# Wider distances between the routing steps of a mixture-of-experts block, and expert rows transposed two blocks ahead

**Trace summary.** How to read it: one execution, slowest core, us unless ns; L and a number is a source line. 1 busy time by engine, 2 the same in 40 slices (tenths; PEclk the granted TensorE clock), 3 DMA queues, 4 the chain that set the end, 5 groups by cost and what they waited for, 6 DMA issues and landing times.

```text
span 611.5 us, 12892 instructions
## 1 busy us (share of the span) xinstructions
PE 476.2 (78%) x4081; PEld 351.8 (58%) x4081; DVE 373.7 (61%) x1273; ACT 350.1 (57%) x948; POOL 314.5 (51%) x486
## 2 busy tenths in 40 slices
PE   6999898969789789789757853112998899898872
PEld 5465565645465455455535531101987898897771
DVE  5888888738659659659629752650555455455451
ACT  3565775947648548458446342112677667676670
POOL 3053446445444657558454367773355545555651
PEclk9999999999989989989869885555699979899995
DMA  9645000000000000000000001112112112212200
GB/s 247 113 97 129 2 1 2 2 1 1 1 2 1 15 6 19 15 10 14 14 9 11 15 9 50 40 41 67 46 50 54 51 52 54 62 47 61 57 10 0
DMA packets 36169, 22.58 MB, mean 37 GB/s; under 512 B 13536, under 2 KB 33755, under 8 KB 36104
## 3 DMA queue, kind: packets, MB, share of 16 engines
q1 hardware_dynamic: 30312, 14.77, 10.4%
q0 software_dynamic: 4960, 6.72, 3.3%
q10 hardware_dynamic: 832, 0.28, 0.2%
HBM read 12.94 MB, written 9.27 MB: 36 GB/s over the span
## 4 chain that ended last, share of the span: by engine, by line
PE 46%; DVE 17%; issue 15%; POOL 11%; ACT 7%; DMA 1%; SPq 0%; POOLq 0%; ACTq 0%
PE bank L1478 15%; PE bank L1464 8%; PE bank L1348 5%; PE bank L1321 5%; PE bank L1423 3%; DVE mx L1014 3%; POOL rows_hbm L580 3%; DVE sm L1022 3%; DVE bd L1036 3%; POOL pn L594 2%; PE bank L1453 2%; PE bank L1412 2%; DVE sc L1017 1%; ACT xn L651 1%; POOL vp L552 1%
## 5 line engine op out<-in xcount | busy, mean ns | idle before, releaser
L594 POOL TENSOR_TENSOR pn<-pe_,rs 128x256 f32<-128x256 f32 x128 | 77.3, 624 | 170.3 <-DVE rs L1025 163.5
L616 POOL DMA_INDIRECT out<-zs x91 | 90.6, 996 | 91.3 <-DVE zs L1177 62.8
L741 ACT ACTIVATE pe_<-sc 128x512 f32<-128x512 f32 x64 | 40.4, 632 | 69.6 <-DVE sc L1017 69.6
L1014 DVE TENSOR_REDUCE mx<-bank 128x8 f32<-128x512 f32 x64 | 43.8, 685 | 57.8 <-PE bank L1321 57.3
L1321 PE MATMUL bank<-bd,aa 128*64 128x128 f32 x1024 | 74.5, 291 | 3.3 <-ACT aa L734 3.2
L1174 DVE SCALAR_TENSOR_TENSOR zs<-bank,zs 128x64 f32<-128x64 f32 x91 | 25.6, 282 | 81.3 <-PE bank L1478 59.9
L580 POOL DMA_INDIRECT rows_hbm<-rowb,posu x64 | 64.9, 1015 | 19.0 <-issue 19.0
L1321 PEld LDWEIGHTS bank<-bd,aa 128*64 128x64 f32 x1024 | 58.3, 143 | 21.5 <-issue 9.1
L1423 PE MATMUL bank<-pt,bt 128*128 128x256 f32 x256 | 67.8, 388 | 3.2 <-ACT zs L754 3.2
L805 ACT COPY zs<-bank 128x128 f16<-128x128 f16 x91 | 26.4, 290 | 49.7 <-PE bank L1453 42.0
L1423 PEld LDWEIGHTS bank<-pt,bt 128*128 128x128 f32 x256 | 44.8, 195 | 7.0 <-ACT pt L749 3.4
(11 more groups left out here) (245 smaller groups left out, 1101.9 us busy)
## 6 DMA issues: line engine op xcount, KB each, us to landing
zs<-rows_hbm SPq DMA_DIRECT2D x91, 66.0 KB
wloc<-in_L_conv_w_local SPq DMA_DIRECT2D x2, 1152.0 KB, 7.6
rows_hbm<-zrow SPq DMA_DIRECT2D x1, 1914.0 KB, 14.6
x_sb<-in_x SPq DMA_DIRECT2D x3, 512.0 KB, 10.6
out<-zs POOLq DMA_INDIRECT x91
wloc<-in_L_ffn_W SPq DMA_DIRECT2D x2, 512.0 KB, 6.5
rows_hbm<-rowb,posu POOLq DMA_INDIRECT x64
wrec<-in_w2b SPq DMA_DIRECT2D x1, 520.0 KB, 4.4
```

The costliest lines, as they stand in the source:

```text
L594: ins = nc.gpsimd.tensor_tensor(pn[:, v % 2, :].rearrange("p (a y k c) -> p a k y c", a=PAIRS, k=2, c=WSZ)[:, :, k], pe_[:, v % 2].rearran ...
L616: nc.gpsimd.indirect_dma_start(out=out, out_offset=bass.IndirectOffsetOnAxis(ap=idx_j, axis=0), in_=ob[:, j % LANES], in_offset=None, boun ...
L1014: nc.vector.tensor_reduce(mx[:, v % 2], src, axis=AX.X, op=ALU.max).then_inc(mx_ready, 1)
```

**Starting point.**

| what | value |
|---|---|
| median of 3 runs | 624.51 us (621.6 to 629.86) |
| the profiled execution's own time | 613.57 us, span 611.5 us |
| busy share: TensorE / VectorE / ScalarE / GpSimd | 78% / 61% / 57% / 51% |
| TensorE busy, 60 to 120 us (attention, before any routing) | 56.66 of 60 us, granted clock 1.00 |
| TensorE busy, 120 to 180 / 180 to 240 / 240 to 300 us (attention and routing) | 48.67 / 52.82 / 50.78 of 60 us |
| TensorE busy, 390 to 420 us (last routing) | 2.03 of 30 us, granted clock 0.50 |
| TensorE busy, 450 to 480 / 510 to 540 us (experts) | 25.73 / 26.95 of 30 us, granted clock 1.00 / 0.89 |

**Reference program.**

```python
# x: (32, 16, 16, 64); 8 heads of 32, windows of 8x8; 8 experts, hidden size 256
x = x + _L0_conv_ref(_ln_c(x), ...)   # q, k, v; attention within 8x8 windows; plus a 3x3
                                      # convolution of v; then the output projection
t = _to_tokens(x)                     # 8192 tokens of 64
# _L0_ffn_ref(_ln_t(t), ...):
gate_logits = xf @ Wg + bg
top_w, top_i = jax.lax.top_k(gate_logits, 2)
top_w = jax.nn.softmax(top_w, axis=-1)
for e in range(8):
    h = gelu(xf @ W1[e] + b1[e], approximate=False)
    out = out + w_dense[:, e:e + 1] * (h @ W2[e] + b2[e])
x = t + out
```

**Patch.** It rewrites the slot table, gives the gate and rank words other places in PSUM, and moves some waits with them. In the expert stage TensorE transposes the rows of block j + 2 between the two products, into a ring of three copies, and VectorE copies them out of PSUM where ScalarE did. `LATE` (the first batch that uses another bank and VectorE for its halves) goes from 6 to 5.

```diff
-LATE = NG // 2 - 2
+LATE = NG // 2 - 3
+WINDOWS = 3
-STEADY = dict(norm=(1, 2, 3), halves=(4, 5, 6, 7), low=(6, 8), turned=9, xs=10, gate=10, gate_out=11, logits=11, top=(13, 13),
-              index=(13, 14), classes=(15, 16), tanh=17, weights=18, ranks=18, ranks_out=19, place=21, send=(22, 23, 24, 25, 26, 27, 28, 29))
-PLANS = {b: STEADY for b in range(4)}
-PLANS[4] = dict(... ranks=15, ranks_out=15, place=16, send=(17, 17, 18, 18, 19, 19, 20, 20))
-PLANS[5] = dict(... ranks=10, ranks_out=11, place=11, send=(13, 13, 14, 14, 15, 15, 16, 16))
-PLANS[6] = dict(... ranks=8, ranks_out=8, place=9, send=(9, 9, 10, 10, 11, 11, 12, 12))
+STEADY = dict(norm=(1, 2, 3), halves=(5, 6, 7, 8), low=(6, 8), turned=13, xs=14, gate=17, gate_out=18, logits=20, top=(21, 21),
+              index=(21, 22), classes=(22, 23), tanh=24, weights=25, ranks=25, ranks_out=26, place=29,
+              send=(29, 30, 31, 32, 33, 34, 35, 36))
+PLANS = {b: STEADY for b in range(2)}
+PLANS[2] = dict(STEADY, send=(29, 30, 30, 31, 31, 32, 32, 33))
+PLANS[3] = dict(STEADY, classes=(22, 22), tanh=23, weights=24, ranks=23, ranks_out=23, place=24, send=(25, 25, 26, 26, 27, 27, 28, 28))
+PLANS[4] = dict(... turned=13, xs=14, gate=15, ... ranks=19, ranks_out=19, place=20, send=(20, 20, 21, 21, 22, 22, 23, 23))
+PLANS[5] = dict(... turned=8, xs=8, gate=9, ... ranks=13, ranks_out=14, place=14, send=(15, 15, 15, 16, 16, 16, 17, 17))
+PLANS[6] = dict(... ranks=8, ranks_out=9, place=9, send=(10, 10, 11, 11, 12, 12, 13, 13))
...
-        def rank_bank(b):
-            return attb if b < 4 else turn[X16]
+        def rank_words(b):
+            n = TG * BATCH[b][1] + 1
+            return turn[XT][:, P:P + n * CLS] if b < WINDOWS else turn[X16][:, 0:n * CLS]
...
+            def window_read(g):          # TensorE, before it writes that bank again
+                for b in range(LATE):
+                    if 4 * g - 1 <= stats_slot(b) + PLANS[b]["turned"] <= 4 * g + 2:
+                        wait(pe, xs2_ready, b + 1)
+                    if 4 * g - 1 <= stats_slot(b) + PLANS[b]["gate"] <= 4 * g + 2:
+                        wait(pe, gate_out_ready, b + 1)
+                    if b < WINDOWS and 4 * g - 1 <= stats_slot(b) + PLANS[b]["ranks"] <= 4 * g + 2:
+                        wait(pe, rank_ready, b + 1)
...
             # ScalarE, expert stage
-            rows_t(0)
             for j in range(BLOCKS):
-                if j + 1 < BLOCKS:
-                    rows_t(j + 1)
                 wait(act, ffn2_done, j - 1)
...
             # VectorE, expert stage
+            def rows_t(j):
+                wait(dve, xt3_done, j + 1)
+                wait(dve, hid_done, 2 * (j - 2))
+                nc.vector.tensor_copy(xtt[:, j % 3], half(xtb[j % 2])[:, 0:P]).then_inc(xt3_ready, 1)
+
+            rows_t(0)
+            rows_t(1)
             for j in range(BLOCKS):
+                if j + 2 < BLOCKS:
+                    rows_t(j + 2)
                 combine(j)
...
             # TensorE, expert stage
             rows_t(0)
+            rows_t(1)
             for j in range(BLOCKS + 1):
-                if j + 1 < BLOCKS:
-                    rows_t(j + 1)
                 if j < BLOCKS:
                     ffn1(j)
+                if j + 2 < BLOCKS:
+                    rows_t(j + 2)
                 if j > 0:
                     ffn2(j - 1)
```

More of the change, by code:

```diff
@@ L98 @@
 NB = len(BATCH)
-LATE = NG // 2 - 2
+LATE = NG // 2 - 3
+WINDOWS = 3
 def stats_slot(b):
     return 4 * (BATCH[b][0] + BATCH[b][1] + 1) + 2
-STEADY = dict(norm=(1, 2, 3), halves=(4, 5, 6, 7), low=(6, 8), turned=9, xs=10, gate=10, gate_out=11, logits=11, top=(13, 13),
-              index=(13, 14), classes=(15, 16), tanh=17, weights=18, ranks=18, ranks_out=19, place=21, send=(22, 23, 24, 25, 26, 27, 28, 29))
-PLANS = {b: STEADY for b in range(4)}
-PLANS[4] = dict(norm=(1, 2, 3), halves=(4, 5, 6, 7), low=(6, 8), turned=9, xs=10, gate=10, gate_out=11, logits=11, top=(12, 12),
-                index=(13, 13), classes=(14, 14), tanh=15, weights=15, ranks=15, ranks_out=15, place=16, send=(17, 17, 18, 18, 19, 19, 20, 20))
@@ L113 @@
[L113 to L116, removed]
@@ L117 @@
-PLANS[7] = dict(norm=(1, 1, 1), halves=(2, 2), low=(3,), turned=3, xs=4, gate=4, gate_out=4, logits=4, top=(5,),
-                index=(5,), classes=(5, 5), tanh=5, weights=5, ranks=6, ranks_out=6, place=7, send=(9, 9, 9, 9))
-PLANS[8] = dict(norm=(1, 1, 1), halves=(2, 2), low=(2,), turned=2, xs=3, gate=3, gate_out=3, logits=3, top=(4,),
+STEADY = dict(norm=(1, 2, 3), halves=(5, 6, 7, 8), low=(6, 8), turned=13, xs=14, gate=17, gate_out=18, logits=20, top=(21, 21),
+              index=(21, 22), classes=(22, 23), tanh=24, weights=25, ranks=25, ranks_out=26, place=29,
+              send=(29, 30, 31, 32, 33, 34, 35, 36))
@@ new lines @@
+PLANS = {b: STEADY for b in range(2)}
+PLANS[2] = dict(STEADY, send=(29, 30, 30, 31, 31, 32, 32, 33))
+PLANS[3] = dict(STEADY, classes=(22, 22), tanh=23, weights=24, ranks=23, ranks_out=23, place=24, send=(25, 25, 26, 26, 27, 27, 28, 28))
+PLANS[4] = dict(norm=(1, 2, 3), halves=(5, 6, 7, 8), low=(6, 8), turned=13, xs=14, gate=15, gate_out=15, logits=16, top=(16, 16),
+                index=(17, 17), classes=(18, 18), tanh=19, weights=19, ranks=19, ranks_out=19, place=20, send=(20, 20, 21, 21, 22, 22, 23, 23))
@@ new lines @@
+PLANS[5] = dict(norm=(1, 1, 1), halves=(2, 3, 4, 5), low=(4, 6), turned=8, xs=8, gate=9, gate_out=9, logits=10, top=(10, 11),
+                index=(11, 11), classes=(12, 12), tanh=13, weights=13, ranks=13, ranks_out=14, place=14, send=(15, 15, 15, 16, 16, 16, 17, 17))
+PLANS[6] = dict(norm=(1, 1, 1), halves=(2, 2, 3, 3), low=(3, 4), turned=5, xs=5, gate=6, gate_out=6, logits=6, top=(6, 6),
+                index=(7, 7), classes=(7, 7), tanh=8, weights=8, ranks=8, ranks_out=9, place=9, send=(10, 10, 11, 11, 12, 12, 13, 13))
@@ L120, with parts @@
+PLANS[7] = dict(norm=(1, 1, 1), halves=(2, 2), low=(3,), turned=4, xs=4, gate=5, gate_out=5, logits=5, top=(5,),
+                index=(5,), classes=(6, 6), tanh=6, weights=6, ranks=7, ranks_out=7, place=7, send=(9, 9, 9, 9))
+PLANS[8] = dict(norm=(1, 1, 1), halves=(2, 2), low=(2,), turned=3, xs=3, gate=3, gate_out=3, logits=3, top=(4,),
                 index=(4,), classes=(4, 4), tanh=4, weights=4, ranks=5, ranks_out=5, place=5, send=(6, 6, 6, 6))
+def parts(b, step, g, u):
+    slots = PLANS[b][step]
+    return [k for k, slot in enumerate(slots if isinstance(slots, tuple) else (slots,)) if stats_slot(b) + slot == 4 * g + u]
@@ L123, in due @@
 def due(step, g, u):
[L125 to L129, removed]
+    return [(b, k) for b in range(NB) for k in parts(b, step, g, u)]
 PAIR_OF = list(itertools.combinations(range(E), 2))
@@ L257, in program @@
         xt0 = ob0 + LANES * C
-        xtt = zf[:, xt0:xt0 + P].bitcast(F16).rearrange("p (s n) -> p s n", s=2)
+        xtt = zf[:, xt0:xt0 + 3 * C].bitcast(F16).rearrange("p (s n) -> p s n", s=3)
         af = aa[:].rearrange("p b a t -> p (b a t)")
         hh = af[:, 0:2 * 4 * P].rearrange("p (s q n) -> p s q n", s=2, q=4)
-        wcur = (records(x_sb[:].rearrange("p t c -> p (t c)"), 0, 4) + records(zf, xt0 + P, 2) + records(af, 2 * 4 * P, 3)
+        wcur = (records(x_sb[:].rearrange("p t c -> p (t c)"), 0, 4) + records(zf, xt0 + 3 * C, 2) + records(af, 2 * 4 * P, 3)
                 + records(bd[:].rearrange("p b t k j -> p (b t k j)"), 0, 2) + records(rowb[:].rearrange("p t r -> p (t r)"), 0, 10))
@@ L385, in rt_bank, with gate_words @@
             return turn[XT] if b < LATE else turn[XSWAP]
-        def rank_bank(b):
-            return attb if b < 4 else turn[X16]
+        def gate_words(b):
+            return rt_bank(b)[:, 0:TG * BATCH[b][1] * 2 * E]
+        def rank_words(b):
+            n = TG * BATCH[b][1] + 1
+            return turn[XT][:, P:P + n * CLS] if b < WINDOWS else turn[X16][:, 0:n * CLS]
         hidb = [[banks[0], banks[1]], [banks[5], banks[6]]]
@@ L667, in gate_out @@
                 wait(act, lg_ready, b - 1)
-                nc.scalar.copy(gx[:, b % 2, 0:n], rt_bank(b)[:, 0:n * 2 * E].rearrange("p (t k e) -> p t k e", t=n, k=2)).then_inc(gate_out_ready, 1)
+                nc.scalar.copy(gx[:, b % 2, 0:n], gate_words(b).rearrange("p (t k e) -> p t k e", t=n, k=2)).then_inc(gate_out_ready, 1)
             def gate_tanh(b):
@@ L681, in ranks_out @@
                 wait(act, pos_ready, b)
-                nc.scalar.copy(rk[:, 0:n + 1], rank_bank(b)[:, 0:(n + 1) * CLS].rearrange("p (t k) -> p t k", k=CLS)).then_inc(rank_ready, 1)
+                nc.scalar.copy(rk[:, 0:n + 1], rank_words(b).rearrange("p (t k) -> p t k", k=CLS)).then_inc(rank_ready, 1)
             def conv_weights_out(u):
@@ L708, in body @@
                 for u in range(TG):
[L709 to L715, removed]
                     if real(nxt):
@@ L789, in body @@
                     for b, k in due("gate_out", g, u):
-                        if b >= LATE or u != 1:
```

(59 more changed lines are left out.)

**Forecast.** TensorE was taken to bound the steady groups while losing 37 us to routing waits; -23 (attention) + 5 (sends) - 9 (expert stage) = -27 us, from 624.5 to about 598 us, between 582 and 617.

**Outcome.** The kernel now needs 4.8% less time.

| | before | after |
|---|---|---|
| median of 10 runs each | 624.41 us (611.22 to 632.15) | 596.58 us (581.82 to 604.28) |
| ratio, 95% interval | | 0.952 (0.934 to 0.970) |
| the profiled execution: own time, span | 613.57 us, 611.5 us | 592.15 us, 590.4 us |

Executions of one kernel differ by up to 4% with the clock that TensorE is granted (after: 581.8 us at a mean of 0.904, 604.3 us at 0.859); the ratio compares the executions that this disturbs least, while the medians take all of them. The slowest execution after (604.28 us) is quicker than the quickest before (611.22 us).

A forecast was written before the change was run, and what follows sets the result against it.

The forecast's parts named there:

- the distances in the slot table: Attention: transposes five slots behind the last low half instead of one, gate products three behind the copy instead of none.
- -23 us for attention: Steady groups: some 23 of 37 us of TensorE's waits come back, the rest turns into waits on VectorE and ScalarE.
- +5 us for the sends: Routing tail: 41 instead of 37 GpSimd sends behind batch 6's norm, 1.27 us each, 5 us lost.
- -9 us for the expert stage: Expert stage: of 16 us of TensorE's waits for row copy and gelu, 9 us gained by copying on VectorE.
- TensorE stands in program order behind routing inputs that come late: Steady groups: TensorE waits for routing with later tiles' attention work behind it, 37 us between 120 and 340 us.
- The three waits: TensorE, 120 to 340 us: low halves 17.2 us, copy before gate products 15.6 us, copied ranks before convolution 4.5 us.
- runs a block earlier on VectorE, which has to fit it between: Expert stage: the row copy leaves ScalarE and fits between VectorE's combines and weight copies; 9 us gain counted on.
- the strongest way to slower: Expert stage: VectorE, in order behind combines, delivers rows late, 0.25 us in each of 91 blocks; about 642 us; slower 0.08.
- the small gain in attention: Part of the strongest way to slower: attention gives back only 10 us.

**Why the prediction was right: the waits of attention paid more, the expert stage cost.**

The forecast was 598 us, and 596.58 us were measured. The main cause is the one that was named, the distances in the slot table: with the table alone the kernel took 582.57 us beside 619.29 us. But two of the three terms were off, in opposite directions: -23 us for attention, +5 us for the sends and -9 us for the expert stage were forecast, and the two traces show -43.8, +5.2 and +17.5 us. The total was right because two errors of 20.8 and 26.5 us nearly cancel, which is luck.

**TensorE stands in program order behind routing inputs that come late, and wider distances free it: right.** The kernel before shows it in the timeline of TensorE (start us, us, line, operation, tiles, count, idle time before and what ended it):

```profile
163.32 1.03 PE L1423 MATMUL bank<-pt,bt 128*128 128x256 f32 x4
168.09 0.78 PE L1274 MATMUL bank<-ident,rowb 128*128 128x128 f16 x8 [3.74 <-POOL rowb L569]
168.80 1.98 PE L1321 MATMUL bank<-bd,aa 128*64 128x128 f32 x16
...
175.84 0.36 PE L1284 MATMUL bank<-wg_hl,xs 128*128 128x16 f16 x8 [2.32 <-ACT xs L661]
176.13 1.09 PE L1321 MATMUL bank<-bd,aa 128*64 128x128 f32 x16
```

The row transposes (L1274) hold up the attention products (L1321) behind them for 3.74 us, the gate products (L1284) for 2.32 us. In the trace after, neither wait is left in the steady batches. Put back in the new kernel, the low halves one slot ahead of the transposes cost 10.7 us of wait (612.87 us), the gate products in the slot of the copy 14.7 us (618.12 us), and both together brought the kernel to 622.71 us, where the kernel before took 622.36 us beside it. The first row load of the expert stage, which the clock behind it does not touch, came 10.9, 18.5 and 25.1 us later for them, of 38.7 us that the change had won there. The Trainium skill (PSUM — Partial Sum Buffer, Engine vs sequencer instructions) says that matmuls start and complete in program order; the trace agrees: the products at 168.80 start only behind the transposes at 168.09.

**The size, "some 23 of 37 us come back, the rest turns into waits of attention": too small.** Attention up to batch 6's norm became 43.8 us shorter. The three waits, 37.3 us, are gone, and only 6.4 us of other waits took their place (5.9 us before, 12.3 us after), where 14 us were allowed for: TensorE's idle time fell by 30.9 us. And the step left out the clock: TensorE's busy time for nearly the same work fell by 13.1 us, as the granted clock rose from 0.92 to 0.97. The rows above show what can follow a wait: the 16 products at 168.80, right behind the 3.74 us, took 1.98 us, at the lower of the two levels for the most part, and the same 16 at 176.13 took 1.09 us. The windows around the wait say so too (length; busy us and instructions of PE, PEld, DVE, ACT, POOL; granted clock; share and GB/s of DMA):

```profile
163.40:166.90 3.50, 0.95 (x5) 0.50 (x4) 1.08 (x3) 2.28 (x5) 1.82 (x4) 1.00 0.01 2
166.90:170.30 3.40, 2.21 (x22) 2.02 (x24) 0.00 (x0) 0.00 (x0) 1.13 (x2) 0.72 0.02 5
```

TensorE was busy 0.95 of 3.50 us, and then the clock fell. VectorE and ScalarE did nothing in the second window, so behind this wait they were no hidden bound. The Trainium skill (TensorE: Matmul & The Clock Gate, Part 1) calls the lower clock the default that activity releases; the trace agrees with 1.00, then 0.72 here, but not in the expert stage, where a stretch of 18 us at 0.51 was busy throughout (the last section).

That the waits made the clock fall is argued and not shown. Of the thirteen waits that the prediction named, nine go with a stretch at the lower level and four, of 1.45 to 3.16 us, do not: behind the 2.32 us above, the clock stayed at 1.00. And with both distances put back, 23.2 us of waits returned, the clock up to batch 6's norm was still 0.97, and the first load came 25.1 us later, little more than the waits:

```profile
120.00:341.40 221.40, 188.97 (x1503) 121.51 (x1502) 158.75 (x503) 144.40 (x315) 124.69 (x226) 0.97 0.03 8
```

**More sends behind the attention, 5 us lost: right.** The traces show 37 sends behind the norm of batch 6 before and 41 after, and the tail grew by 5.2 us, 62.2 to 67.4 us, with the sends at 0.97 + 0.30 us each.

**The expert stage, "I count on 9 us" of gain: the wrong sign.** The new stage, in which the copy of the transposed rows went from ScalarE to VectorE and the transposes a block ahead, made the kernel before 20.2 us slower when it came alone (639.50 us beside 619.29 us; 10.7 us between the lowest runs), and without it the new table gave 582.57 instead of 596.58 us. Set against the kernel before as measured beside each, the last pair is 0.941 and 0.955 by the medians, some 9 us, and 0.939 and 0.952 by the ratios, some 8 us with intervals that overlap. So the stage cost time instead of winning it, somewhere from 8 to 20 us. The step that failed is "runs a block earlier on VectorE, which has to fit it between": the transpose is a block earlier, but VectorE's copy stands behind the combine and the weight copies of the block before, and TensorE needs it soon after. The chain of the kernel after shows the sequence (start us, us, what):

```profile
421.31 2.02 PE bank L1481 x8
...
423.36 0.29 DVE zs L1166
...
423.68 0.28 DVE zs L1169
...
424.07 0.34 DVEq L419
...
424.84 0.23 DVE zs L1176
...
425.12 0.62 PE bank L1467 x8
```

Second product, combine in two steps, the registers for the weight copy, the row copy, and only then the next first product: 1.79 us pass from the end of the second product at 423.33 to 425.12. A block without such a wait takes 1.45 us (first products at 431.20 and 432.65 in the run with the earlier copy). With the copy alone moved ahead of the combine of the block before, TensorE's wait for it fell from 19.2 us in the whole stage to 0.5 us and the kernel took 582.97 us beside 619.29 us, as fast as with the table alone. What the prediction named as the strongest way to slower did happen, VectorE in order delivering late, at less than its price of 23 us and without the small gain in attention that was to go with it.

**What stays open.** In the profiled executions the stage's extra 17.5 us are mostly clock: TensorE's busy time rose by 14.8 us, its idle time by 3.4 us. With the copy moved ahead TensorE's idle time did not fall (29.6 us), its busy time did, to 153.2 us. But the table alone, without VectorE's copies, had an execution at 0.82 in this stage too, and the unchanged stage of the new kernel ran at 0.72 to 0.85 in four traces. How a wait here becomes a stretch at the lower level is therefore not settled, only that the runs with the copy moved ahead are as quick as those with the old stage (582.97 and 582.57 us). Which of the remaining slot changes won the other 13.6 us before the first load was not tried either.

**What to carry to other kernels.**

In a software pipeline the slot of a step must lie behind its input by more than the time that the slowest engine in between needs, above all on the engine that bounds the kernel; the waits for routing inputs on TensorE show such places by name. Put back, they cost about their own length (25.1 us by the first load for 23.2 us of waits); a stretch at the lower clock can come on top. When a copy moves to an engine with more idle time, look at what stands ahead of it in that engine's program, not at the engine's busy share. And measure the parts of a change apart: here one part alone was better than both, by 14 us in the medians and 8 us in the ratios. Where a late stage of the same program differs by up to 18 us with the clock, take the time at which that stage starts as the measure of a change ahead of it.

**What was not expected of the hardware.**

VectorE's copy of the 128 x 128 transposed rows takes 217 ns at the median and ScalarE's 283 ns, so the copy itself got faster while the stage got slower. And the stretches at half clock in the expert stage can be long while TensorE is kept busy. Its products of the kernel after, and the window that follows:

```profile
489.15 0.62 PE L1467 MATMUL bank<-zs,x_sb 128*128 128x128 f16 x8 [0.67 <-DVE zs L1176]
...
493.06 0.62 PE L1467 MATMUL bank<-zs,x_sb 128*128 128x128 f16 x8 [0.83 <-DVE zs L1176]
...
494.96 1.03 PE L1467 MATMUL bank<-zs 128*128 128x128 f16 x8 [0.28 <-DVE zs L1176]
```

```profile
498.00:516.00 18.00, 18.00 (x123) 18.00 (x121) 7.80 (x31) 7.89 (x28) 6.51 (x8) 0.51 0.16 45
```

After waits of 0.67, 0.83 and 0.28 us within six microseconds the same eight products take 1.03 us for 0.62, and TensorE stays at the lower level, 0.51, for the 18 us that follow, in which the profile has it busy throughout.
